# Recommender tower with a cross network on 8 cores: later fold, another order of loading and summing W0, w_hi and w_lo spread, and another tail

**Trace summary.** How to read it: one execution, slowest core, us unless ns; L and a number is a source line. 1 busy time by engine, 2 the same in 40 slices (tenths; PEclk the granted TensorE clock), 3 DMA queues, 4 the chain that set the end, 5 groups by cost and what they waited for, 6 DMA issues and landing times.

```text
span 205.1 us, 3354 instructions; the slowest of 8 cores (199.5 to 205.1 us)
## 1 busy us (share of the span) xinstructions
PE 173.7 (85%) x966; PEld 130.6 (64%) x966; DVE 148.1 (72%) x471; ACT 110.5 (54%) x365; POOL 95.2 (46%) x108
## 2 busy tenths in 40 slices
PE   7905989489899996997499989989991999995995
PEld 3305835367588774785287658867881778784883
DVE  1129998987999967994697999999926668863002
ACT  2026299624876794066476675679672459723001
POOL 3854884926884378855333423615324453340000
PEclk9975799958999999799679999999997579997579
DMA  5997930654207968799597617805598752750000
GB/s 94 271 255 238 288 120 3 108 97 77 38 8 133 168 120 254 162 199 231 135 210 144 110 30 125 147 11 102 107 310 153 130 103 38 133 90 0 3 0 0
DMA packets 17286, 25.36 MB, mean 124 GB/s; under 512 B 3171, under 2 KB 9572, under 8 KB 17268
## 3 DMA queue, kind: packets, MB, share of 16 engines
q0 software_dynamic: 7648, 12.33, 36.6%
q1 hardware_dynamic: 9620, 12.83, 21.1%
HBM read 12.30 MB, written 0.00 MB: 60 GB/s over the span
## 4 chain that ended last, share of the span: by engine, by line
DMA 31%; PE 28%; POOL 12%; issue 12%; DVE 11%; ACT 5%; DVEq 0%; POOLq 0%; ACTq 0%
DMA acc_p<-tmp 26%; POOL raw L455 8%; PE l0bank L854 6%; DMA raw<-tables_dram,idx 3%; PE yq L896 3%; PE yq L897 3%; PE yq L898 3%; PE gx L903 3%; DVE z L385 3%; DVE acc_d L734 2%; PE yq L893 2%; POOL acc_p L488 2%; DVE z_lo L698 1%; ACT w_hi L534 1%; DVE acc_d L756 1%
## 5 line engine op out<-in xcount | busy, mean ns | idle before, releaser
L488 POOL DMA_DIRECT2D acc_p<-tmp x46 | 41.2, 904 | 70.5 <-ACT tmp L584 36.1
L584 ACT ACTIVATE tmp<-yq,xs 128x128 f32<-128x128 f32 x208 | 58.8, 388 | 25.0 <-DMA acc_p<-tmp 9.6
L734 DVE SCALAR_TENSOR_TENSOR acc_d<-yq,xs,acc_d 128x128 f32<-128x128 f32 x208 | 57.3, 344 | 10.0 <-PE yq L898 8.9
L896 PE MATMUL yq<-w_hi,h_hi 128*128 128x512 f32 x117 | 53.6, 458 | 6.4 <-DVE acc_d L734 5.9
L897 PE MATMUL yq<-w_lo,h_hi 128*128 128x512 f32 x117 | 48.0, 410 | 0.0
L898 PE MATMUL yq<-w_hi,h_lo 128*128 128x512 f32 x117 | 47.9, 409 | 0.0
L455 POOL DMA_INDIRECT raw<-tables_dram,idx x32 | 33.5, 1047 | 8.0 <-issue 7.3
L854 PE MATMUL l0bank<-z,w 128*128 128x128 f32 (+1 forms) x124 | 29.8, 376 | 4.5 <-DVE z L385 3.9
L896 PEld LDWEIGHTS yq<-w_hi,h_hi 128*128 128x128 f32 x117 | 23.7, 202 | 11.8 <-DVE acc_d L734 7.0
L854 PEld LDWEIGHTS l0bank<-z,w 128*128 128x128 f32 x124 | 22.8, 232 | 11.7 <-issue 4.5
L898 PEld LDWEIGHTS yq<-w_hi,h_lo 128*128 128x128 f32 x117 | 23.3, 199 | 5.5
(11 more groups left out here) (94 smaller groups left out, 234.3 us busy)
## 6 DMA issues: line engine op xcount, KB each, us to landing
acc_p<-tmp POOLq DMA_DIRECT2D x46, 256.0 KB
w_sb<-w_dram SPq DMA_DIRECT2D x8, 512.0 KB, 4.7
w_sb<-w_dram SPq DMA_DIRECT2D x16, 256.0 KB
w<-wt_dram SPq DMA_DIRECT2D x1, 768.0 KB
w<-w0a_dram SPq DMA_DIRECT2D x1, 704.0 KB
gbuf<-w0b_dram SPq DMA_DIRECT2D x1, 640.0 KB
raw<-tables_dram,idx POOLq DMA_INDIRECT x32
z<-wt_dram SPq DMA_DIRECT2D x1, 512.0 KB
```

Of the source, the lines that this page charges most:

```text
L488: nc.gpsimd.dma_start(acc_p[:, t % 2, chain, :], tmp[:, TMP_INDEX[k] % TMPS, :], accum_op=ALU.add).then_inc(pool_add[chain], 16)
L584: ins = nc.scalar.activation(out[:, m * N:(m + 1) * N], yq[:, k % YBANKS, m * N:(m + 1) * N], ACT.Copy, scale=xs[:, t, i:i + 1])
L734: ins = nc.vector.scalar_tensor_tensor(out=acc[:, cols], in0=yq[:, k % YBANKS, cols], scalar=xs[:, t, i:i + 1], in1=acc[:, cols], op0=ALU. ...
L896: nc.tensor.matmul(bank, h0_hi[:, g % 2, lhs], w1_hi[:, rhs], start=True, stop=False)
```

**Starting point.**

| what | value |
|---|---|
| median of 3 runs | 206.8 us (206.25 to 207.18) |
| the profiled execution | 206.87 us |
| its span on the slowest core | 205.1 us (cores: 199.5 to 205.1) |
| TensorE matmul, busy | 173.7 us, 85% of the span |
| VectorE, busy | 148.1 us, 72% |
| ScalarE, busy | 110.5 us, 54% |
| GpSimd, busy | 95.2 us, 46% |

**Reference program.**

```python
def _cin_layer(x0, xi, W):          # W as (F0, Fi, 128)
    return jnp.einsum('bid,bjd,ijn->bnd', x0, xi, Wr)
e = jnp.stack([tbl_f[ids[:, f]] for f in range(64)], axis=1)   # 512 x 64 x 16
h = e; outs = []
for W in (W0, W1, W2):
    h = _cin_layer(e, h, W); outs.append(h)
z = jnp.sum(jnp.concatenate(outs, axis=1), axis=-1)            # 512 x 384
h = jnp.concatenate([z, dense_ctx], axis=1)                    # 512 x 400
h = jnp.maximum(h @ W_top1 + b_top1, 0.0)                      # 512
h = jnp.maximum(h @ W_top2 + b_top2, 0.0)                      # 256
y = h @ W_top3
```

**Change tried.** W0 comes in three parts instead of two, the third behind the issue of the first four gathers, and VectorE makes all three sums; GpSimd made the second before. All eight w_lo chunks are made by VectorE (two were GpSimd's), and the making of w_hi and w_lo is spread over more slots. The roles alternate more. The fold runs in slots 7 to 10 of the next tile instead of 2 to 5, and the slots of what follows it move along. For the last tile the first fold step comes at slot 126, VectorE copies one half of the last g_product, and the order on TensorE changes. Nine warm-up matmuls run instead of seven. The diff, cut to its core:

```diff
-WARMUP = 7
+WARMUP = 9
...
-    "DDDPFPVPDPPDPDVD",
-    "DFPPVPDPPVPDPDDD",
-    "FPDPPDPDPDPDPDDD",
-    "FPDPPDPDPDPDPDDD",
-    "FPDPPDPDPDPDPDDD",
-    "FPDPPDPDPDPDPDDD",
-    "FPDPPDPDPDPDPDDD",
-    "FPPDPPDPDPDDVDVD",
+    "DDFPPDPVPDPPDVPD",
+    "FPDPPVPDPDPVPDPD",
+    "FDPDPVPDPDPDPDPD",
+    "FDPDPVPDPDPDPDPD",
+    "FDPDPVPDPDPDPDPD",
+    "FDPDPVPDPDPDPDPD",
+    "FDPDPDPDPDPDPDDD",
+    "FPPDPDPDPDVDVVDD",
...
-HIGH_AT = [-1, -1, -1, -1, -1, 0, 9, 8]
-LOW_AT = [-1, -1, 0, 7, 1, 9, 11, 10]
-POOL_CHUNKS = [2, 5]
+HIGH_AT = [-1, 0, 1, 3, 4, 6, 8, 9]
+LOW_AT = [1, 3, 13, 15, 17, 7, 9, 11]
...
-HIGH0_AFTER = 3
+HIGH0_AFTER = 1
 BASE1_AT = 0
-PRODUCTS0_AFTER = 7
-W0_SUM1_AFTER = 6
+W0_SUM_AT = 8
...
-FOLD_SLOTS = [2, 3, 4, 5]
-H1_SLOT = 6
-G_SLOT = 11
-BD_SLOT = 14
+FOLD_SLOTS = [7, 8, 9, 10]
+H1_SLOT = 11
+G_SLOT = 13
+BD_SLOT = 12
...
-LIN1_BEFORE = 1
-H1_BEFORE = 0
+LIN1_BEFORE = 2
+EARLY_FOLD = SLOTS - 2
...
-    return min(k + ADD_LAG, (k // QUADS + 1) * QUADS - 1)
+    t = k // QUADS
+    return min(k + (ADD_LAG if t < TILES - 1 else 1), (t + 1) * QUADS - 1)
...
-        W0_PARTS = [(1, 6), (6, NT0 - 1)]
+        W0_PARTS = [(1, 6), (6, 11), (11, NT0 - 1)]
...
+                if part == 2:
+
+                    sp.wait_ge(lookups_issued, 1)
+                first, last = (0 if part == 0 else a), (NT0 if b == NT0 - 1 else b)
                 sp.dma_start(w0[:, first:last, :], w0a[:, first:last, :]).then_inc(w0_in[part], 16)
                 sp.dma_start(w0b_sb[:, a - 1:b - 1, :], w0b[:, a - 1:b - 1, :]).then_inc(w0_in[part], 16)
-            sp.dma_start(ident[:], eye).then_inc(consts_in, 16)
-            sp.dma_start(mask_sb[:], mask).then_inc(consts_in, 16)
-            sp.dma_start(half_mask[:], mask2).then_inc(consts_in, 16)
-
-            sp.wait_ge(lookups_issued, 1)
+                if part == 0:
+                    sp.dma_start(ident[:], eye).then_inc(ident_in, 16)
...
+                if c == 0:
+                    sp.dma_start(mask_sb[:], mask).then_inc(masks_in, 16)
+                    sp.dma_start(half_mask[:], mask2).then_inc(masks_in, 16)
...
-            def w0_sum_second():
-                a, b = W0_PARTS[1]
-                pool.wait_ge(w0_in[1], 32)
-                nc.gpsimd.tensor_tensor(w0[:, a:b, :], w0[:, a:b, :], w0b_sb[:, a - 1:b - 1, :], ALU.add).then_inc(w0_sum1, 1)
...
-                for half in range(2):
+                for half in range(2 if t < TILES - 1 else 1):
...
-            act.wait_ge(g_ready, TILES)
+            g_out(TILES - 1)
+            act.wait_ge(g_taken_last, 1)
             copy(h1sum[:], small[:, 0:S], h2sum_ready)
-            g_out(TILES - 1)
...
+            def w0_add(part):
+                a, b = W0_PARTS[part]
+                dve.wait_ge(w0_in[part], 32)
+                nc.vector.tensor_tensor(w0[:, a:b, :], w0[:, a:b, :], w0b_sb[:, a - 1:b - 1, :], ALU.add).then_inc(w0_sum[part], 1)
...
+                if k == SLOTS - 1:
+                    dve.wait_ge(fold, 4 * t + 1)
...
+                        dve.wait_ge(acc_half, 2 * (accs_by(t + 1) - last))
                         dve.wait_ge(act_quad, acts_by(t + 1))
                     else:
                         dve.wait_ge(fold, 4 * t + 1)
+                        if last:
+                            dve.wait_ge(acc_half, 2 * accs_by(t + 1))
...
-            w0_sum_first()
+            w0_add(0)
+            w0_add(1)
...
+                if n == W0_SUM_AT:
+                    w0_add(2)
...
+                if s == EARLY_FOLD:
+                    fold_step(TILES - 1, 0)
...
-            for step in range(4):
+            for step in range(1, 4):
                 fold_step(TILES - 1, step)
             h1_low(TILES - 1)
+            dve.wait_ge(g_ready, TILES)
+            s0 = S - TS // 2
+            nc.vector.tensor_copy(gbuf[:, :, s0:S].rearrange("p i s -> p s i"), g_halves[1].rearrange("p (s i) -> p s i", i=F)
+                                  ).then_inc(g_taken_last, 1)
...
-                pe.wait_ge(h1_lo_ready, t + 1)
+                pe.wait_ge(h1_hi_ready, t + 1)
                 pe.wait_ge(bd_ready, 2 * (t + 1))
                 if t >= 1:
                     pe.wait_ge(g_taken, 2 * t)
                 terms = ((h1_hi, bd_hi), (h1_hi, bd_lo), (h1_lo, bd_hi))
                 for e, (left, right) in enumerate(terms):
+                    if left is h1_lo:
+                        pe.wait_ge(h1_lo_ready, t + 1)
...
+            g_product(TILES - 1)
             pe.wait_ge(top_in, TOP_LOADED)
             pe.wait_ge(h0_summed, NG)
             all_m = range(H1 // P)
-            for m in all_m:
-                if m == LIN1_BEFORE:
-                    g_product(TILES - 1)
-
+
+            def lin1_first(m):
                 bank_free(SLOTS - 1 - (SLOTS - 1 - m) % YBANKS)
                 cols = slice(m * P, (m + 1) * P)
                 nc.tensor.matmul(yq[:, m, 0:S], wt1_sb[:, 0, cols], h0sum[:], start=True, stop=False)
                 nc.tensor.matmul(yq[:, m, 0:S], wt1d_sb[:, cols], dense_t[:], start=False, stop=False)
 
-            pe.wait_ge(h2sum_ready, 1)
-            h2_bank = YBANKS - 1
-            bank_free(SLOTS - 1 - (SLOTS - 1 - h2_bank) % YBANKS)
-            h2_turn(0)
-            for m in range(H1_BEFORE):
-                lin1_h1(m)
-
-            pe.wait_ge(g_taken, 2 * TILES)
+            for m in range(LIN1_BEFORE):
+                lin1_first(m)
+
+            pe.wait_ge(g_taken, 2 * TILES - 1)
+            pe.wait_ge(g_taken_last, 1)
             for i in range(F):
                 layer2(1, i)
 
+            for m in range(LIN1_BEFORE, H1 // P):
+                lin1_first(m)
+            pe.wait_ge(h2sum_ready, 1)
             pe.wait_ge(ones_ready, 1)
             for half in range(H2 // P):
                 nc.tensor.matmul(lin2_out[half * S:(half + 1) * S, :], ones[:], bt2_sb[:, half * P:(half + 1) * P],
                                  start=True, stop=False)
-            for m in range(H1_BEFORE, H1 // P):
+            for m in all_m:
                 lin1_h1(m)
+            h2_bank = YBANKS - 1
+            bank_free(SLOTS - 1 - (SLOTS - 1 - h2_bank) % YBANKS)
+            h2_turn(0)
             h2_turn(1)
             pe.wait_ge(h2sum_ready, 2)
             for m in all_m:
```

More of the change, by code:

```diff
@@ L104 @@
 EARLY = -1
-HIGH_AT = [-1, -1, -1, -1, -1, 0, 9, 8]
-LOW_AT = [-1, -1, 0, 7, 1, 9, 11, 10]
-POOL_CHUNKS = [2, 5]
+HIGH_AT = [-1, 0, 1, 3, 4, 6, 8, 9]
+LOW_AT = [1, 3, 13, 15, 17, 7, 9, 11]
 HIGH_ORDER = sorted(range(CHUNKS), key=lambda c: HIGH_AT[c])
 LOW_ORDER = sorted(range(CHUNKS), key=lambda c: LOW_AT[c])
-POOL_LOWS = [c for c in LOW_ORDER if c in POOL_CHUNKS]
-DVE_LOWS = [c for c in LOW_ORDER if c not in POOL_CHUNKS]
-HIGH0_AFTER = 3
+HIGH0_AFTER = 1
 BASE1_AT = 0
-PRODUCTS0_AFTER = 7
-W0_SUM1_AFTER = 6
+W0_SUM_AT = 8
 def spread(g, head, tail):
@@ L273, in tower @@
         looked_up = [sem(f"looked_up{g}") for g in range(NG)]
-        consts_in = sem("consts_in")
-        w0_in = [sem("w0_in0"), sem("w0_in1")]
-        w0_sum0, w0_sum1 = sem("w0_sum0"), sem("w0_sum1")
+        ident_in = sem("ident_in")
+        masks_in = sem("masks_in")
+        w0_in = [sem("w0_in0"), sem("w0_in1"), sem("w0_in2")]
+        w0_sum = [sem("w0_sum0"), sem("w0_sum1"), sem("w0_sum2")]
         w0_hi_ready = sem("w0_hi_ready")
@@ L280, in tower @@
         w1_hi_ready = sem("w1_hi_ready")
-        w1_lo_dve = sem("w1_lo_dve")
-        w1_lo_pool = sem("w1_lo_pool")
+        w1_lo_ready = sem("w1_lo_ready")
         w2_in = sem("w2_in")
@@ L312, in tower @@
         g_taken = sem("g_taken")
+        g_taken_last = sem("g_taken_last")
         l2_ready = sem("l2_ready")
@@ L406, in _ @@
             for part, (a, b) in enumerate(W0_PARTS):
-                first, last = (0 if part == 0 else a), (b if part == 0 else NT0)
+                if part == 2:
+                    sp.wait_ge(lookups_issued, 1)
+                first, last = (0 if part == 0 else a), (NT0 if b == NT0 - 1 else b)
                 sp.dma_start(w0[:, first:last, :], w0a[:, first:last, :]).then_inc(w0_in[part], 16)
                 sp.dma_start(w0b_sb[:, a - 1:b - 1, :], w0b[:, a - 1:b - 1, :]).then_inc(w0_in[part], 16)
-            sp.dma_start(ident[:], eye).then_inc(consts_in, 16)
-            sp.dma_start(mask_sb[:], mask).then_inc(consts_in, 16)
-            sp.dma_start(half_mask[:], mask2).then_inc(consts_in, 16)
-            sp.wait_ge(lookups_issued, 1)
+                if part == 0:
+                    sp.dma_start(ident[:], eye).then_inc(ident_in, 16)
             for c in range(CHUNKS):
@@ L434, in _ @@
             sp.wait_ge(w1_hi_ready, CHUNKS)
-            sp.wait_ge(w1_lo_dve, len(DVE_LOWS))
-            sp.wait_ge(w1_lo_pool, len(POOL_LOWS))
+            sp.wait_ge(w1_lo_ready, len(LOW_ORDER))
             bring_base(3)
@@ L457, in lookup @@
                                              ).then_inc(looked_up[g], 16)
[L459 to L463, removed]
             def block_diagonal(t):
```

(26 more changed lines are left out.)

**After the run.** The kernel now needs 2.2% more time.

The changed kernel takes 211.2 us (median of 4 runs, 210.89 to 211.88; a fifth took 209.93) against 206.53 us for the kernel before, run beside it. The ratio is 1.022 (95% interval 1.016 to 1.028): slower beyond the noise, while it stays open whether by as much as 2%. In some executions one die is over 1% longer than the other at a lower clock; the ratios leave these out, the medians do not. The profiled execution took 211.3 us, its spans are 202.0 to 209.4 us, and the page is that of core 0. On two cores (2 and 3) it had a higher granted clock than on the others.

The account below looks back on a forecast made before the run. The prediction took TensorE to bound the kernel whenever fed, so its idle time and the half clock after it count. Start 3.5, middle 7 and end 2.5 sum to 13 us, less 1 for another slowest core: 195 us, range 189.5 to 200.5.

Parts of the forecast that it names:

- The fold's waits for the DMAs go away: Middle: the fold waits 13.9 us for accumulating DMAs, 4.4 at worst; about three slots, some 3 us, are gained.
- So 7 us of the 12 us of stops and half clock are saved: Middle: two TensorE stops with the half clock after them cost about 12 us; later fold and alternating roles save 7.
- The start saves 3.5 us: Start: W0's last third behind the gathers and two operations taken off GpSimd save 3.5 us in sum.
- The tail saves 2.5 us: End: an early fold step, last adds sooner and the last copy shared by two engines save 2.5 us.
- the 6 us that were counted: Start and end together: savings of 3.5 us and 2.5 us.
- The rival told in the prediction: W0's last third and added w_lo chunks make VectorE late, DMAs miss the fold, stops stay: about 209 us; slower 0.06.
- The sum among the products: Start: the change puts up to about 0.8 us of W0 sum on VectorE between the products.

**Why the prediction was wrong.**

It forecast 195 us, faster with 0.90, and the kernel takes 211.2 us where the kernel before takes 206.5 us. The main cause: the late fold leaves only two slots from the start of h1's split (slot 11, h1_lo in 12) to g_product (slot 13), where there were five (slots 6 and 11). TensorE takes its work in order and stands there. On core 5 it waits 9.1 us before g_product instead of 2.6 us, on the other cores 6.4 to 14.1 us instead of 2.9 to 4.6 us. With the fold and h1 two slots earlier and nothing else changed the kernel takes 203.1 us, 8.1 us less. With g_product three slots earlier in the kernel before, that one takes 214.8 us, 8.5 us more than beside it.

These waits took the place of the stops that the late fold removed, so they explain why no gain came. That the kernel ends above the time of before, and not level with it, goes together with a lower granted clock, for which the forecast had no term; see "The clock" below.

- **The fold's waits for the DMAs go away.** Right: 13.9 us became 0.2 us, and the 4 us stops of TensorE behind them are gone.
- **So 7 us of the 12 us of stops and half clock are saved.** The 12 us were two stops of 3.7 and 4.2 us and 2.5 us of half clock behind each (12.9 us by this sum). This step failed. It counted only the wait that the fold itself ends and took the slots of what follows the fold to move along without a price. The diff had it: the fold moves five slots, g_product only two. The stops moved to g_product. From slot 40 to the last slot of core 5 TensorE stood 9.2 of 103 us; with the fold and h1 two slots earlier it stood 0.6 of 92 us, with the same 411 matmuls and nearly the same clock.
- **Why the split is late at all.** h1 passes through two engines that have other work in order. ScalarE scales quads first and can wait there for a free tmp buffer, which an accumulating DMA still reads (13.6 us in all on core 5, 9.6 us before; 7.5 us once, at 79 to 86 us, behind which TensorE stood 4.7 us). So these DMAs still hold TensorE up, by another way. VectorE has a V add ahead of h1_lo in the slots of tile 7; it took 2.24 us beside GpSimd's making of bd_hi and bd_lo, and 0.69 us without.
- **The start saves 3.5 us.** That the start gets shorter was right and the size too small: the first quad comes 6.4 us earlier on core 5 (18.75 instead of 25.12 us). That the saving reaches the end was wrong. The lead of core 5 is 10.2 us at slot 16, 5.0 us at slot 18 and 0.4 us at slot 40. The base of group 2, needed at slot 17, is gathered and loaded at its own pace: its first load begins at 37.56 us instead of 39.20 us. TensorE waits 5.0 us for it, and the clock is 0.54 from 43 to 50 us. It is not the only thing there: with the gathers of group 2 issued first this wait vanished, but on cores 0 to 3 TensorE then waited 3.7 us for VectorE, which was making three w_lo chunks. With the start of before put back the kernel takes 210.3 us, so the lead is worth nothing measurable.
- **The tail saves 2.5 us.** On core 5 the time from the first matmul of the last quad to the end is 23.9 us instead of 25.8 us (204.1 - 180.2, 205.1 - 179.3), so 1.9 us. But a g_product wait of 2.65 us now stands just ahead of it, in tile 7's slots. With the fold and the middle roles of before, but new start and new tail, the kernel takes 206.6 us (204.6 to 208.1): together they bring nothing clear of this scatter, and not the 6 us that were counted.
- **The rival told in the prediction** (VectorE late from W0's last third and the added w_lo chunks, stops that stay, then 209 us) came near the time for another reason. The sum among the products took 0.82 us, as counted, and the fold did meet its DMAs. The w_lo chunks do make VectorE late at slot 17, but there TensorE still waits for the base, so they show only once the base comes early.
- **The clock.** In the profiled execution of the changed kernel six of eight cores run at a granted clock of 0.81 from about 41 to 57 us on; in its four other executions all eight have a mean of 0.81 to 0.84. The kernel before had 0.88 to 0.93 in its profiled execution. On core 0, the slowest, TensorE stands 10.6 us from slot 40 to the last slot, before 10.5 us; its matmuls there take 96.9 us instead of 87.5 us. Cores 2 and 3, at 0.91 and 0.92, end at 202 us, near before (199.5 and 201.9 us), the six others at 204.1 to 209.4 us. So the clock is very likely a part of the 4.7 us above the time of before. It is not what keeps the kernel from being faster: with the fold and h1 two slots earlier it has 0.82 to 0.84 on all cores and takes 8 us less, and with the start of before it has about 0.9 on six cores and takes 210.3 us. At the higher clock TensorE stands longer before g_product (14.1 and 13.3 us on cores 2 and 3, 6.4 to 10.6 us on the others), which hides a part of what the clock costs. No run changes the clock alone, so its share stays open.

The Trainium skill, page "SBUF — State Buffer", section "Terms", says that VectorE and GpSimd share a port pair and that the loser is blocked for the whole instruction. The trace agrees with that as far as it goes: two products took 2.65 us beside a GpSimd operation of 2.47 us, and 0.49 us with GpSimd's sums taken away.

**What to carry to other kernels.**

When a step is moved later to meet its input, move what hangs on it by as much, or count the slots left between each producer and the in-order engine that consumes it: here two slots instead of four cost 8 us. Check a distance by changing it alone, in both kernels; it is one constant. A gain early in the program counts only as far as the next thing with a pace of its own, here the gathers of the third group and behind them VectorE's w_lo chunks, so look for that first. Before a loss is laid to waits, lay the busy time of the same matmuls and the clock beside them: on the slowest core here the waits were as long as before and the matmuls 9.4 us longer.

**What was not expected of the hardware.**

- **A third granted clock.** Besides 1.00 (2.4 GHz) and 0.50 (1.2 GHz) the profile shows 0.81 of full speed, about 1.95 GHz, in these executions granted in pairs of cores. Spans and mean clocks after:

```profile
core 2: 202.3 us, clock 0.913
core 3: 202.0 us, clock 0.916
core 4: 208.4 us, clock 0.815
core 5: 204.1 us, clock 0.825
```

From 55 us on core 5 is never granted more than 0.81; cores 2 and 3 are never granted 0.81, only 1.00 and 0.50. With the start of before put back only cores 0 and 1 have it in the profiled execution. The Trainium skill, page "TensorE: Matmul & The Clock Gate", Part 1, tells of a peak-current limiter that takes a whole die to 13/16 of the clock, 1.95 GHz, once three of its cores run dense matmuls. The level agrees with the 0.81 here. That the whole die falls does not: cores 0 and 1 of the changed kernel had 0.81 while cores 2 and 3 of the same die kept 1.00. What brings it on was not tried by itself.
- **More gathers ahead can hold the whole start.** Eight more gathers issued early delayed the first result of layer 0 on core 4 from 19.34 to 26.62 us, with the three compute engines idle, and the kernel took 216.5 us instead of 211.2 us. The cause is open.
